# Softmax normalisation: VectorE reciprocal and diagonal matrix replaced by ScalarE Ln and Exp with a row-wise scale

**Trace summary.** One profiled execution on the slowest core, in us unless ns is written; L12 is line 12 of the kernel. 1 busy time (PEld: TensorE's weight loads), 2 busy tenths in 40 slices (PEclk: granted clock), 3 DMA queues, 4 the chain that ended last, 5 costly groups with the idle time before them and its releaser, 6 DMA issues.

```text
span 15232.4 us, 103727 instructions; the slowest of 8 cores (15205.4 to 15232.4 us)
## 1 busy us (share of the span) xinstructions
PE 6545.2 (43%) x28623; PEld 2851.2 (19%) x29008; DVE 4209.6 (28%) x6379; ACT 2838.7 (19%) x5088; POOL 322.1 (2%) x608
## 2 busy tenths in 40 slices
PE   3333333223455532446723333333143665234555
PEld 0222222001112211212202222211021222011122
DVE  2322222352222134221132222232522121532221
ACT  0233333002200002310013333320131010022000
POOL 0000000000000000000000000000000000000000
PEclk6555555655567765557855555556555777555677
DMA  3000000100011200002220000001000212000113
GB/s 105 0 1 1 1 1 1 51 2 1 3 25 33 58 6 0 1 16 36 41 72 1 1 1 1 1 22 31 0 1 5 39 32 48 3 0 3 25 33 77
DMA packets 118390, 295.47 MB, mean 19 GB/s; under 512 B 34754, under 2 KB 47298, under 8 KB 104386
## 3 DMA queue, kind: packets, MB, share of 16 engines
q0 software_dynamic: 86864, 162.67, 6.5%
q1 hardware_dynamic: 30964, 126.15, 2.4%
HBM read 414.65 MB, written 35.18 MB: 30 GB/s over the span
## 4 chain that ended last, share of the span: by engine, by line
PE 40%; DVE 24%; issue 16%; ACT 14%; DMA 4%; ACTq 1%; DVEq 1%; SPq 0%; POOLq 0%; POOL 0%
PE ps_a L114 16%; DVE s_statc L114 7%; PE ps_sc L114 7%; PE ps_pt L114 7%; PE ps_b L114 6%; PE ps_cx L114 5%; ACT ptO_b L114 4%; DVE s_xb L114 2%; DVE rbuf_b0L L112 1%; DVE rbuf_b1L L112 1%; ACT pt_b0L L114 1%; ACT pt_b1L L114 1%; ACT pa_b1L L114 1%; ACT pa_b0L L114 1%; ACT paO_b L114 1%
## 5 line engine op out<-in xcount | busy, mean ns | idle before, releaser
L114 PE MATMUL ps_pt<-s_diag,paO_b 128*128 128x128 bf16 x4352 | 674.0, 299 | 1830.8 <-ACT ptO_b L114 1788.0
L114 DVE TENSOR_REDUCE s_statc<-ps_sc 128x1 f32<-128x640 f32 (+15 forms) x1024 | 1040.7, 1016 | 871.3 <-PE ps_pt L114 789.3
L114 ACT ACTIVATE paO_b<-ps_sc,s_statc,s_onecol_f 128x128 bf16<-128x128 f32 (+15 forms) x512 | 643.5, 1257 | 2230.3 <-DVE s_statc L114 2230.2
L114 ACT CAST ptO_b<-ps_pt 128x512 bf16<-128x512 f32 (+3 forms) x1280 | 667.6, 522 | 761.5 <-PE ps_pt L114 717.5
L114 PEld LDWEIGHTS ps_pt<-s_diag,paO_b 128*128 128x128 bf16 x4352 | 405.1, 129 | 2122.7 <-issue 2117.6
L114 PE MATMUL ps_cx<-ptO_b,ckvTM_b 128*128 128x128 bf16 x4352 | 544.4, 305 | 524.7 <-ACT ptO_b L114 524.7
L114 PE MATMUL ps_a<-nn_b0L,w1s_b0L 128*128 128x512 bf16 x1380 | 474.6, 502 | 518.8 <-DVE h1b_b0L L114 341.4
L114 PE MATMUL ps_a<-nn_b1L,w1s_b1L 128*128 128x512 bf16 x1380 | 474.0, 502 | 518.6 <-DVE h1b_b1L L114 341.5
L114 DVE CAST ctxT_b<-ps_cx 128x128 bf16<-128x128 f32 x512 | 149.3, 292 | 1649.1 <-PE ps_cx L114 1630.3
L114 PE MATMUL ps_sc<-ckvT_b,qlT_b 128*128 128x512 bf16 (+3 forms) x1150 | 507.9, 555 | 106.1 <-ACT paO_b L114 44.8
L114 PEld LDWEIGHTS ps_cx<-ptO_b,ckvTM_b 128*128 128x128 bf16 x4352 | 425.1, 137 | 635.9 <-issue 635.9
(11 more groups left out here) (229 smaller groups left out, 8658.3 us busy)
## 6 DMA issues: line engine op xcount, KB each, us to landing
u_wms<-wmodh SPq DMA_DIRECT2D x8, 3072.0 KB, 12.4
w1s_b0L<-w1a POOLq DMA_DIRECT2D x88, 256.0 KB, 3.8
w1s_b0L<-w1g POOLq DMA_DIRECT2D x88, 256.0 KB, 4.5
w2s_b0L<-w2b POOLq DMA_DIRECT2D x32, 704.0 KB, 6.3
w1s_b1L<-w1a POOLq DMA_DIRECT2D x88, 256.0 KB, 3.8
w1s_b1L<-w1g POOLq DMA_DIRECT2D x88, 256.0 KB, 4.5
w2s_b1L<-w2b POOLq DMA_DIRECT2D x32, 704.0 KB, 6.3
s_xb<-xT SPq DMA_DIRECT2D x16, 1024.0 KB, 15.1
```

The source lines that it names most:

```text
L114: fn = lambda e, m=method, a=args, k=kwargs: getattr(e, m)(*a, **k)
```

**Starting point.**

- time, median of 3 runs: 15243.94 us (15228.88 to 15256.29)
- profiled execution, its own time: 15234.21 us
- profiled execution, span of the slowest core: 15232.4 us (cores 15205.4 to 15232.4)
- TensorE matmul busy: 6545.2 us (43%), 28623 instructions
- VectorE busy: 4209.6 us (28%), 6379 instructions
- ScalarE busy: 2838.7 us (19%), 5088 instructions
- chain that ended last, by engine: PE 40%, DVE 24%, issue 16%, ACT 14%, DMA 4%
- granted TensorE clock, mean of the cores: 0.605 to 0.609 of full speed

**Computes.**

```python
def _L0_attn_ref(...):                       # T = 2048, C = 1024, 16 heads, latent 128
    c_kv = x @ W_dkv.T
    q = (x @ W_dq.T @ W_uq.T).reshape(B, T, NH, HS).transpose(0, 2, 1, 3)
    ql = jnp.einsum('bhtd,hdl->bhtl', q, k_eff)
    scores = jnp.einsum('bhtl,bsl->bhts', ql, c_kv) / math.sqrt(HS)
    scores = jnp.where(mask[None, None], scores, -jnp.inf)      # causal
    attn = jax.nn.softmax(scores, axis=-1)
    ctx = jnp.einsum('bhts,bsl->bhtl', attn, c_kv)
    ...
def local_attention(q, k, v):                # per layer, WINDOW = 512
    sim = jnp.einsum('bhwid,bhwjd->bhwij', bq, bk)
    sim = jnp.where(mask, -jnp.finfo(sim.dtype).max, sim)
    attn = jax.nn.softmax(sim, axis=-1)
    out = jnp.einsum('bhwij,bhwjd->bhwid', attn, bv)
...
h = _layernorm(x, axis=-1) * (1 + ca) + sa
x = x + ga * _L0_attn_ref(h, ...)
h = _layernorm(x, axis=-1) * (1 + cb) + sb
x = x + gb * _L0_ffn_ref(h, ...)             # 2 x (local attention, gated MLP)
```

**Patch.** The reciprocal of a row sum s is taken on ScalarE as Exp(-1 x Ln(s)), two instructions on a 128x1 column (128x2 in the windowed stage). VectorE multiplies the exponentials in place, row by row, with the result, over all keys of the tile (two instructions in the windowed stage, one a head). The transposes read the constant identity; the reciprocal, the drain behind it and the scaled identity are gone. A constant column of -1 is added.

```diff
--- before.py
+++ after.py
@@ -299,6 +299,7 @@
     i1024 = SB("s_i1024", [128, 1])
     i64 = SB("s_i64", [128, 1])
     epscol = SB("s_epscol", [128, 1])
+    negone = SB("s_negone", [128, 1])
     modc = SB("s_modc", [128, 96])
     qscol = SB("s_qscol", [128, 8])
     b1acS = SB("s_b1ac", [128, 2 * NJ]); b1gcS = SB("s_b1gc", [128, 2 * NJ])
@@ -331,6 +332,7 @@
     pr.op("vector", "memset", i1024[:, :], 1.0 / 1024.0, inc=[V])
     pr.op("vector", "memset", i64[:, :], 1.0 / 64.0, inc=[V])
     pr.op("vector", "memset", epscol[:, :], 1.0e-5, inc=[V])
+    pr.op("vector", "memset", negone[:, :], -1.0, inc=[V])
     consts_v = V.at()
     consts_l = (LS.at(), LG.at())
 
@@ -651,8 +653,7 @@
                             pr.op("tensor", "matmul",
                                   ps_pt[:, 128 * (j - j0):128 * (j - j0 + 1)],
                                   paO[:, 2048 * par + 128 * j:2048 * par + 128 * (j + 1)],
-                                  diag2[:, 128 * par:128 * (par + 1)],
-                                  start=True, stop=True,
+                                  idn[:, :], start=True, stop=True,
                                   wait=[(V.sem, diag_v)] + gw("ps_pt"), inc=[Tc])
                         pr.op("scalar", "copy", ptO[:, 128 * j0:128 * (j0 + jn)],
                               ps_pt[:, 0:128 * jn], wait=[Tc.at()], inc=[Cc])
@@ -698,14 +699,19 @@
                           wait=[mask_v] + ([pt_state[par]] if par in pt_state else []),
                           inc=[Cc])
                     guard["ps_sc"] = (Cc, Cc.n)
-                    exp_c = Cc.at()
                     guard[("st", par)] = (Cc, Cc.n)
-                    pr.op("vector", "reciprocal", statc[:, 4 * par + 2:4 * par + 3],
-                          statc[:, 4 * par + 1:4 * par + 2], wait=[exp_c], inc=[V])
-                    pr.bar("vector")
-                    pr.op("vector", "tensor_scalar", diag2[:, 128 * par:128 * (par + 1)],
-                          idn[:, :], statc[:, 4 * par + 2:4 * par + 3], None, ALU.mult,
-                          wait=([pt_state[par]] if par in pt_state else []), inc=[V])
+                    pr.op("scalar", "activation", statc[:, 4 * par + 3:4 * par + 4],
+                          statc[:, 4 * par + 1:4 * par + 2], AF.Ln, inc=[Cc])
+                    pr.op("scalar", "activation", statc[:, 4 * par + 2:4 * par + 3],
+                          statc[:, 4 * par + 3:4 * par + 4], AF.Exp,
+                          scale=negone[:, :], inc=[Cc])
+                    rc_c = Cc.at()
+                    pr.op("vector", "tensor_scalar",
+                          paO[:, 2048 * par:2048 * par + slen],
+                          paO[:, 2048 * par:2048 * par + slen],
+                          statc[:, 4 * par + 2:4 * par + 3], None, ALU.mult,
+                          wait=[rc_c] + ([pt_state[par]] if par in pt_state else []),
+                          inc=[V])
                     if prev is not None:
                         flush_prev(prev)
                     prev = (ti, par, V.n)
@@ -907,9 +913,7 @@
                                           ps_pt[:, 128 * (j - j0):128 * (j - j0 + 1)],
                                           pa4[:, (2 * par + hh) * 1024 + 128 * j:
                                               (2 * par + hh) * 1024 + 128 * (j + 1)],
-                                          diag2[:, (2 * par + hh) * 128:
-                                                (2 * par + hh) * 128 + 128],
-                                          start=True, stop=True,
+                                          idn[:, :], start=True, stop=True,
                                           wait=[(V.sem, diag_v)] + gw("ps_pt"),
                                           inc=[Tc])
                                 pr.op("scalar", "copy",
@@ -998,22 +1002,27 @@
                                                            if par in pt_state else []),
                                           inc=[Cc])
                                 guard["ps_sc"] = (Cc, Cc.n)
-                                exp_c = Cc.at()
                                 guard[("st", par)] = (Cc, Cc.n)
-                                pr.op("vector", "reciprocal",
+                                pr.op("scalar", "activation",
                                       statc[:, 4 * par:4 * par + 2],
-                                      statc[:, 4 * par + 2:4 * par + 4],
-                                      wait=[exp_c], inc=[V])
-                                pr.bar("vector")
+                                      statc[:, 4 * par + 2:4 * par + 4], AF.Ln,
+                                      inc=[Cc])
+                                pr.op("scalar", "activation",
+                                      statc[:, 4 * par:4 * par + 2],
+                                      statc[:, 4 * par:4 * par + 2], AF.Exp,
+                                      scale=negone[:, :], inc=[Cc])
+                                rc_c = Cc.at()
                                 for hh in range(2):
                                     pr.op("vector", "tensor_scalar",
-                                          diag2[:, (2 * par + hh) * 128:
-                                                (2 * par + hh) * 128 + 128],
-                                          idn[:, :],
+                                          pa4[:, (2 * par + hh) * 1024:
+                                              (2 * par + hh) * 1024 + klen],
+                                          pa4[:, (2 * par + hh) * 1024:
+                                              (2 * par + hh) * 1024 + klen],
                                           statc[:, 4 * par + hh:4 * par + hh + 1],
                                           None, ALU.mult,
-                                          wait=([pt_state[par]]
-                                                if par in pt_state else []), inc=[V])
+                                          wait=[rc_c] + ([pt_state[par]]
+                                                         if par in pt_state else []),
+                                          inc=[V])
                                 if prev is not None:
                                     flush_prev(prev)
                                 prev = (cc, w, qi, klo, klen, par, V.n)
```

**Effect.** The kernel now needs 3.4% more time.

| | before | after |
|---|---|---|
| time, median | 15234.08 us (15206.56 to 15256.29) | 15762.32 us (15716.21 to 15792.87) |
| ratio, 95% interval | | 1.0344 (1.0328 to 1.0361) |
| profiled execution: its own time, and span | 15234.21 us, 15232.4 us | 15749.17 us, 15747.4 us |
| VectorE busy, instructions | 4209.6 us, 6379 | 4268.2 us, 5612 |
| ScalarE busy, instructions | 2838.7 us, 5088 | 3220.2 us, 6624 |

The kernel is slower by 3.4%, 528 us between the medians. ScalarE's busy time grew by 381.5 us, VectorE's by 58.6 us.

A forecast was written before the change was run, and what follows sets the result against it. The prediction took the per-tile chain of waits through ScalarE as the bound: Ln and Exp add 0.65 us in each of 768 tiles, 500 us, with nothing back from VectorE and nothing for the scale. Forecast 15,740 us, range 15,480 to 16,100.

The forecast's parts named there:

- the chain of waits: In both attention stages, once a tile: scores, row maximum, exponential, read of the sum, copies of the tile before, product, next scores.
- this one point: ScalarE's gap between read of the sum and copy of the tile before, 0.09 us; Ln and Exp both on the path.
- The price: Ln and Exp in each of 512 + 256 tiles: 0.26 and 0.16 us plus 0.09 us steps, say 0.65 us; 500 us.
- What the sum left out: The sum took 0.65 us in all 768 tiles of both attention stages, 500 us, with no separate term for first tiles.
- nothing comes back for VectorE's reciprocal, drain and diagonal: VectorE's removed work in each tile ends while ScalarE already copies, so it is off the path and gives nothing back.
- the in-place scale is free: VectorE's scale, up to about 0.81 us, runs beside copies, product and next scores that take longer; counted as nothing.
- the diagonal: VectorE's scaled identity in the kernel before, claimed to end while ScalarE already copies, so off the path.
- The rival of two loads of ScalarE's function table in each tile: If Ln and Exp never share a table, two loads a tile add 1970 us: about 17,710 us; chance 0.2.
- The path to no slowdown: Ln and Exp end while next scores wait anyway; VectorE sets the chain, losing reciprocal and drain: about 15,200 us; faster 0.02.

**Why the prediction was right.**

The main cause: Ln and Exp stand in ScalarE's queue between the read of the row sum and the copies of the tile before, and there the chain of waits has no slack. With only these two instructions added to the kernel before, and their result read by nothing, the time rose by 3.38% (1.0301 to 1.0374 as a ratio); the whole change cost 3.44% (1.0328 to 1.0361).

- That ScalarE is idle most of the time and yet critical at this one point was right. It was busy 19% of the span before, but the copy started 0.09 us after the read of the sum had ended. After the change the copy starts 0.96 us after the start of the read instead of 0.28 us.
- The price, forecast at 0.65 us a tile and 500 us, was 0.68 us: Ln 0.20, Exp 0.29 and about 0.09 us of step behind each. Times 768 tiles that is 522 us, and the medians differ by 528 us. Both instructions had been put a little too low, at 0.16 and 0.26 us. With the two steps that made 0.60 us; the 0.65 us was a choice between 0.5 and 0.7 us and no reading, and that it came nearer to 0.68 us was in part luck. On these sizes the Trainium skill ("ScalarE: Activation LUTs", section "What ACT_TABLE_LOAD costs") gives 186 ns plus 0.833 ns an element, and about 93 ns for each column operand; by these figures the estimate is 187 ns for one element and 280 ns with the column. The trace is 14 to 16 ns above it: 203 ns and 294 ns.
- What the sum left out: the first tile of each head has no tile before it, so no copies that Ln and Exp could hold up. There the next maximum waits in VectorE's queue behind the in-place scale, which waits for Exp, and the next exponential comes 0.26 us later than before, the median over the heads. With Ln and Exp alone, or with the in-place scale alone, it came at most 0.01 us later; so this small part, some 8 us over 32 heads, is the scale's wait for Exp. With 0.26 us for all 36 tiles that come first (in the four of the windowed stage it was 0.12 us), an estimate, the sum is 732 x 0.68 + 36 x 0.26 = 507 us; by the interval of the ratio the loss lies between 500 and 550 us.
- That nothing comes back for VectorE's reciprocal, drain and diagonal, and that the in-place scale is free, was right as far as can be measured: with the reciprocal on VectorE and the in-place scale kept, the kernel took 15255.77 us, 1.0011 of the kernel before (0.9987 to 1.0035). The scale takes 503 ns in the mean, but it runs beside the copies, and VectorE then waits some 2.5 us for the product in a tile of 1024 keys. One reading behind the forecast was a little off: the diagonal did not end while ScalarE copied, but 0.18 us after the first copy (2041.95 against 2041.77), before the next copy. Little hung on it: in the causal stage TensorE waited 12.3 us for the diagonal in all.
- The rival of two loads of ScalarE's function table in each tile, given a chance of 0.2 and 17,710 us, did not come: there are 29 loads before and after, though Exp, Ln and copies now alternate 768 times. So Ln and Exp ran from one loaded table. The Trainium skill ("ScalarE: Activation LUTs", section "Table sets: the hidden batching unit") lists one set that holds both, and the trace agrees.
- The path to no slowdown, in which the two instructions end in time that is waited for anyway, was wrong for the place where they were put, but nearly right for another: with Ln, Exp and the scale issued behind the copies the kernel took 15336.23 us, 0.75% more than before (1.0048 to 1.0102) in place of 3.44%.

**What to carry to other kernels.**

An engine that is busy 19% of the time can still have a point in its queue where nothing may be added: look at which instruction follows, how long after its release it starts, and whether the chain of waits goes on through it. Here it started 0.09 us after its release and the next scores hung on it, so the two new instructions were paid in full, each time round: 0.68 us in 768 tiles makes 522 us, and 528 us were measured. VectorE's doubled scale, in a real gap, was free. Work whose result is needed late belongs behind the work that others wait for, and then the smallest tiles and the last tile of a loop need a look of their own, since little or nothing covers it there.

**What was not expected of the hardware.**

- A ScalarE instruction on one element a partition is not small: 203 ns (294 ns with a column as scale) plus a step of about 0.09 us to the next one that waits for it. VectorE's reciprocal on the same column takes 165 ns.
- The chain's shares by engine can mislead: ACT went from 14% to 20% and "issue" from 16% to 11%. Part of this is naming. By the page of the profile Ln and Exp have only 3% of the chain (`ACT s_statc`). A causal exponential stands mostly as "issue" in the chain of the kernel before (the first lines), and as ScalarE's own in that of the kernel after (the last; start us, length us, what; tiles of 1152 and of 1408 keys):

```profile
2039.70 0.07 ACT paO_b L114
2039.77 1.14 issue
2040.91 0.20 ACT paO_b L114
```

```profile
2034.08 1.62 ACT paO_b L114 x2
```

The shares by engine in the kernel after:

```profile
PE 40%; DVE 23%; ACT 20%; issue 11%; DMA 4%; ACTq 1%; DVEq 1%; SPq 0%; POOLq 0%; POOL 0%
```

So the shares of two chains can be compared only by someone who knows what each counts where.
